# Early normalised tiles for the first experts, and another order of maxima, scores and values in two attentions

## The diff under test

In `attention_all`, moments become roots by a power on GpSimd, and VectorE, TensorE and ScalarE normalise, turn and copy the first four tiles inside the attention's last step and its tail. In `experts`, ScalarE takes no root and loads no table for it, the first group is skipped, GpSimd takes the roots of the last two tiles, and ten keep-warm matmuls around the first turn go. In `own_stages`, the third and the fourth attention get another order.

```diff
+FIRST = 4
+def inverse_roots(chip, chain, pool, tiles):
+    n = tiles.stop - tiles.start
+    chain(pool.tensor_scalar(chip.wide[:, tiles], chip.moments[:, tiles, 1], LN_EPS, 1.0, ALU.add, ALU.mult))
+    return pool.tensor_tensor(chip.roots[:, tiles], chip.wide[:, tiles], chip.minus_half[:, :].to_broadcast([P, n]), ALU.pow)
+
+def normalised(eng, chip, t):
+    return eng.tensor_scalar(chip.xn[:, t, :], chip.x[:, t, :], chip.moments[:, t, 0:1], chip.roots[:, t:t + 1],
+                             ALU.subtract, ALU.mult)
...
 # attention_all, tensor
             weigh(B - 1, (B - 1) % 2, H // QUARTER - 1)
+            pe.wait_ge(first_normed, 1)
+            for t in range(FIRST):
+                i = pe.transpose(c.psum[MAXB[0]][:, t * P:(t + 1) * P], c.xn[:, t, :], c.ident[:, :])
+            i.then_inc(first_turned, 1)
...
 # scalar
             take_pv(B - 1, 1)
+            act.wait_ge(first_turned, 1)
+            act.activation(c.xnT[:, 0:FIRST * P], c.psum[MAXB[0]][:, :], ACT.Copy)
             take_o(B - 1)
...
 # vector, last step
+                    if ends and h == LAG:
+                        dve.wait_ge(first_rooted, 1)
+                        for t in range(FIRST):
+                            i = normalised(dve, c, t)
+                        i.then_inc(first_normed, 1)
...
 # gpsimd
+                if b == 4:
+                    pool.wait_ge(measured, FIRST)
+                    inverse_roots(c, chain, pool, slice(0, FIRST)).then_inc(first_rooted, 1)
+            pool.wait_ge(measured, TILES - OWN)
+            inverse_roots(c, chain, pool, slice(FIRST, TILES - OWN))
...
 # experts
-    BEFORE_TURN = {"capacity": 8, "nearest": 16, "top": 8}[kind]
-    BEHIND_TURN = {"capacity": 2, "nearest": 4, "top": 2}[kind]
+    BEFORE_TURN = {"capacity": 0, "nearest": 16, "top": 8}[kind]
+    BEHIND_TURN = {"capacity": 0, "nearest": 4, "top": 2}[kind]
...
             def turn(g):
+                if shared and g == 0:
+                    return
...
-            act.activation(warm[:, 0:1], c.eps[LN_EPS], ACT.Sqrt)
-            if shared:
-                for tiles, ready in ((EARLY, 0), (LATE, 1)):
-                    at_least(act, norm.spread, ready)
-                    act.activation(norm.rstd[:, tiles], norm.st[:, tiles, 1], ACT.Sqrt, bias=c.eps[LN_EPS]).then_inc(norm.rooted, 1)
...
             act.activation(warm[:, 1:2], c.eps[LN_EPS], ACTF)
-            norm.scalar(act, 0, TURNED[0])
+            if not shared:
+                norm.scalar(act, 0, TURNED[0])
...
 # vector
-                for n, (tiles, groups) in enumerate(((EARLY, (0, 1)), (LATE, (norm.groups - 1,)))):
-                    dve.wait_ge(norm.rooted, n + 1)
-                    dve.reciprocal(norm.rstd[:, tiles], norm.rstd[:, tiles]).then_inc(norm.inverted, 1)
...
+                for g in (1, norm.groups - 1):
+                    if g > 1:
+                        dve.wait_ge(norm.rooted, 1)
+                    for t in norm.of(g):
+                        i = normalised(dve, c, t)
+                    i.then_inc(norm.normed, 1)
...
 # gpsimd
-                pool.wait_ge(norm.inverted, 1)
+                making = Chain(pool, made)
                 for g in BESIDE:
                     for t in norm.of(g):
...
+                        i = normalised(pool, c, t)
+                        if t == norm.per * g:
+                            pool.wait_ge(norm.spread, 1)
+                            inverse_roots(c, making, pool, LATE).then_inc(norm.rooted, 1)
                     i.then_inc(normed_beside, 1)
...
 # own_stages, tensor, third attention
+        a2.max_scores(pe, 1, 5)
         a2.turn_max(pe, 1, 0)
         a2.warm(pe, 1, 1)
-        a2.max_scores(pe, 1, 5)
+        a2.max_scores(pe, 1, 6)
         a2.scores(pe, 1, 0)
         a2.scores(pe, 1, 1)
-        a2.max_scores(pe, 1, 6)
+        a2.max_scores(pe, 1, 7)
         a2.scores(pe, 1, 2)
         a2.turn_heads(pe, 0, 1)
-        a2.max_scores(pe, 1, 7)
...
         a2.scores(pe, 1, 6)
+        a2.scores(pe, 1, 7)
         a2.weigh(pe, 1, 2)
-        a2.scores(pe, 1, 7)
...
 # fourth attention
+        a3.max_scores(pe, 1, 0)
         a3.scores(pe, 0, 4)
+        a3.max_scores(pe, 1, 1)
         a3.scores(pe, 0, 5)
-        a3.max_scores(pe, 1, 0)
+        a3.max_scores(pe, 1, 2)
         a3.weigh(pe, 0, 1)
         a3.scores(pe, 0, 6)
-        a3.max_scores(pe, 1, 1)
+        a3.max_scores(pe, 1, 3)
+        a3.scores(pe, 0, 7)
         a3.weigh(pe, 0, 2)
-        a3.scores(pe, 0, 7)
-        a3.max_scores(pe, 1, 2)
+        a3.max_scores(pe, 1, 4)
         a3.turn_heads(pe, 0, 0)
         a3.weigh(pe, 0, 3)
-        a3.max_scores(pe, 1, 3)
+        a3.max_scores(pe, 1, 5)
+        a3.turn_max(pe, 1, 0)
         a3.warm(pe, 1, 1)
-        a3.max_scores(pe, 1, 4)
-        a3.warm(pe, 1, 1)
-        a3.turn_max(pe, 1, 0)
-        a3.max_scores(pe, 1, 5)
+        a3.max_scores(pe, 1, 6)
         a3.scores(pe, 1, 0)
         a3.scores(pe, 1, 1)
-        a3.max_scores(pe, 1, 6)
+        a3.max_scores(pe, 1, 7)
         a3.scores(pe, 1, 2)
         a3.turn_heads(pe, 0, 1)
-        a3.max_scores(pe, 1, 7)
...
         a3.scores(pe, 1, 6)
-        a3.weigh(pe, 1, 2)
         f3.turn(pe, 0)
         a3.scores(pe, 1, 7)
+        a3.weigh(pe, 1, 2)
...
 # scalar: the copy of the first values one exponent earlier in both, stack(1, 1) one exponent later in the fourth
+        a2.take_values(act, 1, 0)
         a2.exponent(act, 1, 6)
-        a2.take_values(act, 1, 0)
...
 # vector, in both: the first heads of the first tile behind the last two maxima
-        a2.take_heads(chain, dve, 0, 0)
         a2.head_max(dve, 1, 6)
         a2.head_max(dve, 1, 7)
+        a2.take_heads(chain, dve, 0, 0)
         a2.take_heads(chain, dve, 0, 1)
...
 # fourth: the first heads of the second tile ahead of the experts' shares
         f3.rank(chain, dve, 0)
+        a3.take_heads(chain, dve, 1, 0)
         f3.share(chain, dve, 0)
         for e in range(f3.E):
-            if e in (0, 1):
-                a3.take_heads(chain, dve, 1, e)
+            if e == 1:
+                a3.take_heads(chain, dve, 1, 1)
```

More of the change, by code:

```diff
@@ L107, in __init__ @@
         self.moments = sb("moments", [P, TILES, 2])
+        self.roots, self.wide, self.minus_half = sb("roots", [P, TILES]), sb("wide", [P, TILES]), sb("minus_half", [P, 1])
         self.xnT = sb("xnT", [P, N])
@@ L217, in tensor, with scalar @@
         i.then_inc(self.turned, 1)
-    def scalar(self, act, g, bank, place=0, n=1):
-        act.wait_ge(self.turned, g + n)
+    def scalar(self, act, g, bank, place=0, n=1, skipped=0):
+        act.wait_ge(self.turned, g + n - skipped)
         width = self.per * P
@@ L283, in attention_all @@
         measured = sem("measured")
+        first_rooted, first_normed, first_turned = sem("first_rooted"), sem("first_normed"), sem("first_turned")
         dve_own, pool_own = sem("dve_own"), sem("pool_own")
@@ L884, in _ @@
                     pool.iota(c.rev[:, :], [[-1, 32]], base=32, channel_multiplier=0, allow_small_or_imprecise_dtypes=True)
+                    chain(pool.memset(c.minus_half[:, :], -0.5))
+                if b == 4:
[3 more added lines that the diff above has]
+            inverse_roots(c, chain, pool, slice(FIRST, TILES - OWN))
 class Keys:
@@ L1235, in turn @@
             def turn(g):
-                at_least(pe, norm.copied, g - 1)
+                if shared and g == 0:
+                    return
+                at_least(pe, norm.copied, g - 1 - shared)
                 if shared and g in BESIDE:
@@ L1240, in turn @@
                 elif shared:
-                    norm.tensor(pe, xr, g, TURNED[g], norm.normed, count=min(g, 2) + 1)
+                    norm.tensor(pe, xr, g, TURNED[g], norm.normed, count=min(g, 2))
                 else:
@@ L1245, in logits_of @@
             def logits_of(g):
-                pe.wait_ge(norm.copied, g + 1)
+                at_least(pe, norm.copied, g + 1 - shared)
                 at_least(pe, scores_copied, g - 1)
@@ L1276, in count_places @@
                 pe.wait_ge(sel_ready, 1)
-                pe.wait_ge(made, 3)
+                pe.wait_ge(made, 4)
                 bank = c.psum[COUNTS]
@@ L1321, in _ @@
             pe.wait_ge(weights_in, n_weights_in)
-            pe.wait_ge(norm.copied, 1)
+            at_least(pe, norm.copied, 1 - shared)
             for n in range(UNITS):
@@ L1336, in _ @@
                 if host is not None and n == KEYS_AT:
-                    pe.wait_ge(norm.copied, norm.groups)
+                    pe.wait_ge(norm.copied, norm.groups - shared)
                     host.tensor_keys(pe)
@@ L1363, in _ @@
             chain = Chain(act, act_own)
-            act.activation(warm[:, 0:1], c.eps[LN_EPS], ACT.Sqrt)
-            if shared:
-                for tiles, ready in ((EARLY, 0), (LATE, 1)):
-                    at_least(act, norm.spread, ready)
```

(21 more changed lines are left out.)

## The computation

```python
def _layernorm(x, axis=-1, eps=1e-05):
    m = jnp.mean(x, axis=axis, keepdims=True)
    v = jnp.var(x, axis=axis, keepdims=True)
    return (x - m) / jnp.sqrt(v + eps)

# each attention (the second masked, the third with rotary embedding and causal, the fourth with masked keys)
att = softmax(einsum('bhqd,bhkd->bhqk', q, k) * hd ** -0.5)
o = einsum('bhqk,bhkd->bhqd', att, v) @ Wo.T

x = x + _L0_xattn_ref(_layernorm(x), ctx_1024, ...)
x = x + _L0_ffn_ref(_layernorm(x), ...)   # 32 gated experts, top 4 of 4 groups, with a capacity counted over all tokens
x = x + _L1_xattn_ref(_layernorm(x), ctx_1024, ...)
x = x + _L1_ffn_ref(_layernorm(x), ...)   # 8 experts, the nearest centroid
x = x + _L2_xattn_ref(_layernorm(x), ctx_1024, ...)
x = x + _L2_ffn_ref(_layernorm(x), ...)   # layer norm, quantised row, ternary weight
x = x + _L3_xattn_ref(_layernorm(x), ctx_1024, ...)
x = x + _L3_ffn_ref(_layernorm(x), ...)   # 16 experts, top 4
```

## The kernel as it stood

| | before |
|---|---|
| median of 3 runs | 419.23 us (419.02 to 422.24) |
| profiled execution, its own time | 420.08 us |
| its span, slowest core | 418.4 us (all cores 410.7 to 418.4) |
| granted TensorE clock, all cores | 0.982 to 0.996 |
| TensorE matmul (PE) busy | 370.1 us, 88% |
| TensorE weight load (PEld) busy | 270.9 us, 65% |
| VectorE (DVE) busy | 249.9 us, 60% |
| ScalarE (ACT) busy | 260.6 us, 62% |
| GpSimd (POOL) busy | 149.1 us, 36% |

### Profiler output for the unedited kernel

The page is one execution under the profiler, slowest core; times in us unless marked ns, Lnnn a source line. Parts: engine busy times, 40 slices in busy tenths (PEclk is TensorE's granted clock), DMA queues, the critical chain, the costliest instruction groups (busy, mean ns, idle before and its releaser), DMA issues. The chain is left out here.

```text
span 418.4 us, 9285 instructions; the slowest of 8 cores (410.7 to 418.4 us)
## 1 busy us (share of the span) xinstructions
PE 370.1 (88%) x3301; PEld 270.9 (65%) x3301; DVE 249.9 (60%) x789; ACT 260.6 (62%) x604; POOL 149.1 (36%) x318
## 2 busy tenths in 40 slices
PE   4598999999998987899997998989878978999996
PEld 1365656665664643478895655988555545999995
DVE  5976777777777732349575673777556755342121
ACT  5167888887886884676864457324452355775753
POOL 7455383483352110539975541250122101000000
PEclk9599999999999999999999999999999999999999
DMA  6614556556446400550201598120400000000000
GB/s 175 129 42 115 148 159 153 136 161 165 123 141 179 174 2 1 164 229 2 75 2 31 107 289 345 40 75 16 188 2 0 2 1 3 0 2 7 4 0 9
DMA packets 39782, 37.61 MB, mean 90 GB/s; under 512 B 3717, under 2 KB 36664, under 8 KB 38712
## 3 DMA queue, kind: packets, MB, share of 16 engines
q1 hardware_dynamic: 39736, 37.01, 30.5%
HBM read 29.78 MB, written 7.21 MB: 88 GB/s over the span
## 5 line engine op out<-in xcount | busy, mean ns | idle before, releaser
L701 DVE TENSOR_REDUCE a_nmax<-bank 128x2 f32<-128x512 f32 x128 | 82.5, 687 | 28.7 <-PE bank L417 27.9
L636 ACT ACTIVATE a_probs<-bank 128x512 f32<-128x512 f32 x128 | 70.2, 607 | 13.7 <-PE bank L440 13.0
L417 PE MATMUL bank<-ks,qs 96*128 96x256 bf16 x256 | 49.5, 274 | 4.6 <-DMA ks<-a_k_dram 3.8
L2273 PE MATMUL bank<-xnT,expert_weights 128*128 128x128 f32 x384 | 50.9, 277 | 0.0
L440 PE MATMUL bank<-qs,ks 128*128 128x256 bf16 x256 | 48.8, 274 | 2.2 <-ACT qs L604 2.2
L2273 PEld LDWEIGHTS bank<-xnT,expert_weights 128*128 128x128 f32 x384 | 46.5, 192 | 0.7 <-issue 0.4
L1863 DVE TENSOR_REDUCE h_nmax<-bank 128x2 f32<-128x512 f32 (+1 forms) x48 | 30.0, 643 | 16.6 <-PE bank L1848 13.0
L458 PE MATMUL bank<-a_probs,vaug 128*32 128x256 f32 x512 | 34.3, 385 | 2.5 <-ACT a_probs L636 2.5
L1944 ACT ACTIVATE own_probs<-bank 128x512 f32<-128x512 f32 (+1 forms) x48 | 26.2, 561 | 14.6 <-PE bank L1933 14.3
L440 PEld LDWEIGHTS bank<-qs,ks 128*128 128x128 bf16 x256 | 20.9, 97 | 18.0 <-issue 7.3
L1296 PE MATMUL bank<-xnT,expert_weights 128*128 128x256 f32 x132 | 31.0, 384 | 0.6 <-ACT xnT L223 0.3
(11 more groups left out here) (338 smaller groups left out, 763.2 us busy)
## 6 DMA issues: line engine op xcount, KB each, us to landing
expert_weights<-in_f_weights SPq DMA_DIRECT2D x8, 1024.0 KB, 11.6
expert_weights<-in_f_weights SPq DMA_DIRECT2D x8, 792.0 KB, 6.5
ks<-a_k_dram SPq DMA_DIRECT2D x32, 96.0 KB, 4.1
expert_weights<-in_f_weights SPq DMA_DIRECT2D x4, 768.0 KB, 10.2
qs<-a_q_dram SPq DMA_DIRECT2D x14, 192.0 KB, 4.0
a_k_dram<-a_parts SPq DMA_DIRECT2D x8, 192.0 KB, 2.0
a_q_dram<-a_parts SPq DMA_DIRECT2D x7, 192.0 KB, 2.1
ks<-a_k_dram SPq DMA_DIRECT2D x6, 192.0 KB, 3.2
```

The costliest lines, as they stand in the source:

```text
L417: i = pe.matmul(bank[:, t * S:(t + 1) * S], q[:, t * P:(t + 1) * P], k, start=True, stop=True)
L636: act.activation(probs[:, h % (2 * QUARTER), :], c.psum[SCB[(H * b + h) % len(SCB)]][:, :], ACT.Exp, scale=SCALE).then_inc(exp_done, 1)
L701: dve.tensor_reduce(nmax[:, h // 8, :, h % 8], c.psum[MAXB[h % 2]][:, :].rearrange("p (t k) -> p t k", t=2), AXX, ALU.max, negate=True).th ...
L2273: i = pe.matmul(bank[:, b * P:(b + 1) * P], self.w[:, e, b, :], h.xnT, start=True, stop=True)
```

## Forecast, written ahead of the run

The prediction took TensorE, working in program order, as the bound, so gains come from removing its waits: 3.0 - 0.3 + 0.4 + 2.0 = 5.1 us, taking 419.2 to 414.1 us, range 410.8 to 418.0.

## Measured

Change in run time: -1.4%.

| | before | after |
|---|---|---|
| median of four runs | 419.17 us (419.02 to 422.24) | 414.05 us (413.41 to 415.41) |
| ratio | | 0.9861, 95% interval 0.9828 to 0.9894 |
| profiled execution, its own time | 420.08 us | 413.86 us |
| its span, slowest core | 418.4 us (410.7 to 418.4) | 411.1 us (406.0 to 411.1) |

A forecast was written before the change was run, and what follows sets the result against it.

The forecast's parts named there:

- maxima issued earlier: Fourth attention: four reductions of 0.69 no longer wait for their scores; the experts behind start 2.0 us earlier.
- first maxima turned 1.5 us earlier: Fourth attention: TensorE, which waited until 341.46 for the split of the first maxima, makes the first turn 1.5 us earlier.
- four tiles that lie ready at the opening: Start of the first experts: TensorE can project at about 165.0 instead of 169.64; 3.0 us of the 4.6 us stays.
- the tail of the first attention: Early turns and the copy fall into waits of the attention's tail and cost at most 0.3 us.
- the third group: First experts: GpSimd still normalises this group, also takes a root, and ends near 169.4 instead of 170.5.
- the step that failed: Third attention: the copy wait goes and VectorE's chain for the quantised tile comes forward, a gain of 0.4 us.
- the wait of 0.96 us for ScalarE's copy: Third attention: the last values wait 0.96 us for this copy before the change; the wait goes.
- VectorE's chain: Third attention: the work finishing the quantised tile TensorE turns next, at 314.63 before, comes 0.3 to 0.5 us earlier.
- strongest way to the other side: Both attentions and the start: head turns wait longer and GpSimd's group swallows the start's gain, which gives 422 us.
- the head turns: Third and fourth attention: they wait behind two more maxima of 0.69, 1.4 us each, with TensorE standing behind them.
- GpSimd swallowing the start: First experts: GpSimd's group swallows the start's gain, part of the way to 422 us.
- two table loads: Start of the first experts: ScalarE loads tables for root and gate; one load of 1.28 remains, result taken about 166.5.

## Afterwards

### Why the time came out as predicted, by terms that did not

The measured 414.05 us lies where the prediction put it, at 414.1, but by luck: two of its terms were too small, one had the wrong sign, and the slowest core's time fell by less than the 5.96 us by which the stretches of the kernel became shorter in their medians.

**The main cause.** The steady part of the gain is the new order of the fourth attention. With that order alone the kernel took 0.9934 of the time before (0.9908 to 0.9959), 2.8 us of the 5.1. Its stretch, from the second quantised multiplication to the last experts' first projection, fell from 24.93 us or more to 22.06 in each of the 48 cores traced with it. With the old order 9 of 16 cores also lost time to a half-clock stretch there, which made theirs up to 27.70; with the new order none has. The prediction gave this part 2.0 us for maxima issued earlier, with the first maxima turned 1.5 us earlier. The mechanism held: TensorE turned the first maxima without its wait of 0.83 and 2.08 us earlier, and the last maximum started 1.86 us behind that turn, instead of 2.95 in a core with the whole clock and 3.57 in the slowest one. So the last maximum came 3.18 us earlier, and the work behind it gave 0.31 of that back. The term was sized too small, 2.0 for 2.9. The order of the maxima and VectorE's order changed together, so what each of them brings is not separated.

**The start of the first experts.** The prediction took 3.0 us for four tiles that lie ready at the opening, less 0.3 for the tail of the first attention. The first projection did come 4.62 us earlier and the third group's turn did become GpSimd's to set. All eight cores of the changed kernel's profile gained 3.6 to 4.2 us here, and the tail cost next to nothing: from the last weighing of the values to the opening it took 6.47 or 6.48 us in every core, 6.45 before. So the net term of 2.7 is too small by about 1 us in an undisturbed core. The prediction measured the third group by the end of GpSimd's work, 169.4 instead of 170.5. But before, TensorE came to turn that group only 2.45 us after GpSimd had finished it, 7.98 us behind the opening, and now it turns it at 4.38.

What the prediction did not count is that cores can lose this gain again. With the opening unfilled, 14 of 40 traced cores lost time there: 9 to a half-clock stretch that begins near 2.2 us behind the opening and cost 1.5 to 5.9 us, and the others to a small load that the earlier scores now wait for, up to 1.6 us. Such a load came late in one of eight cores of the kernel before as well, 4.8 us after its issue, but there the first scores began only 7.0 us behind the opening. With the ten keep-warm matmuls put back, none of eight cores lost the clock, for 1.05 us more work; that the missing matmuls are what let the clock fall was only argued, since those eight cores were of another chip than the nine.

With the start alone changed, the median core gained 2.9 us and the time of the slowest core was 0.9988 of before (0.9949 to 1.0028), that is nothing measurable. Why the start alone gave nothing while the whole change gave more than the fourth attention alone is not settled: the intervals are wide (0.9988 times 0.9934 is 0.9922, and the whole measured 0.9861), and a disturbed core in any stage sets the time. One could think that the new fourth attention takes half-clock stretches off the slowest core. The runs with it alone do not show that: there the median core gained 2.7 us and the slowest 2.8.

**The third attention: the step that failed.** The prediction counted 0.4 us of gain, because the wait of 0.96 us for ScalarE's copy goes and VectorE's chain would come 0.3 to 0.5 earlier. The wait went and the last exponent came 1.55 us earlier. But the chain came 0.1 us later, not earlier: the first heads were put behind two more maxima, TensorE stood 0.71 us for them, and the chain hangs on those heads. So TensorE finished early only to stand 1.81 us for the quantised tile, and in all eight cores of the changed kernel's profile the clock fell to half for the next 3.4 us, so that four keep-warm matmuls took 1.91 instead of 1.03 us in the slowest one. The stretch between the two quantised multiplications grew from 11.39 to 12.19 us and the part is a loss of 0.9. With the old order put back it was 11.39 again in every core. With seven keep-warm matmuls in the wait, and nothing else changed, it was 11.39 as well and no core had the half clock. With the wait unfilled, 20 of 24 traced cores had it, and the four others took 11.39 or 11.40 us. So the loss of 0.8 us is the clock's, which falls in most cores when TensorE stands there and in none when it is kept busy; the order itself costs 0.1.

**The prediction's strongest way to the other side**, 422 us, named the head turns waiting behind two more maxima, 1.4 us in each attention, and GpSimd swallowing the start. The head turns did wait, 0.71 us in the third attention and 0.60 in the fourth, about half of the price given or less; GpSimd's group did set the third turn, but earlier than before all the same.

**ScalarE's table.** The prediction told the start through two table loads. One load of 1.28 us put back moved ScalarE's first result by 1.5 us and neither the third group's turn (4.38 us behind the opening) nor the routing's first step (13.63), so that part of the story carried no time.

### What to carry to other kernels

Moving an engine's work forward pays only as far as the next thing it waits for; ask what that is, and whether the wait that opens in front of it can cost TensorE its clock. Keep-warm matmuls that seem to be pure overhead are best taken out as a change of their own: where the work ahead of them becomes quicker, a wait moves, and whether they were needed can then be read from the granted clock. In an eight-core kernel timed by its slowest core, a change that shortens the median core and adds a stretch that some cores lose at random can be worth nothing, so read all cores of a trace and not the slowest alone.

### What the runs showed of the hardware

A wait of 1.8 us in which TensorE did nothing came with the half clock in 20 of 24 cores, and the same wait filled with seven keep-warm matmuls in none of eight. The waits of 0.96 and 0.72 us around the opening of the first experts were followed by it in 9 of 40, at the same place of the program each time. A small load issued at that opening landed after 2.5 to 2.8 us in 33 of those 40 cores and after 3.4 to 6.1 in seven, and TensorE waited for it in each of these seven. A power on GpSimd took 1.98 us for ten columns of 128 partitions and 0.73 for two. Away from the clock and the loads, the stretches of the program repeat closely: 11.39 to 11.40 us between the two quantised multiplications in all 44 traced cores that kept the clock there.
